# Local q, k and v projections with plain fp32 operands, one product each, in a two-layer attention kernel

### What is the reference?

```python
x = _layernorm(x + attention_with_lora(x))          # (32, 512, 256)
# light branch of the second block
h = _ln(x, ln_w, ln_b)
qkv = h @ Wqkv.T                                    # 256 -> 3 * 512
q, k, v = jnp.split(qkv, 3, axis=-1)                # 8 heads of 64, windows of 64 rows
sim = jnp.einsum('bhnid,bhnjd->bhnij', q, expand(k)) * SCALE
o = jnp.einsum('bhnij,bhnjd->bhnid', softmax(sim), expand(v))
light = o @ Wout.T
# heavy branch: 50 rounds of balancing scores, top-k, attention over 128 x 256 rows
x = _layernorm(x + light + heavy)
```

### What does the change do?

The rows `xlT` and the weights `wl` are kept once, in fp32. Each of the two chunks of a lp tile takes one fp32 matmul in place of three F32R matmuls. ScalarE writes `xlT` straight from the transpose in PSUM; its second copy into the high part (L613) and VectorE's subtraction for the low part (L763) are gone, and TensorE waits for ScalarE's copy of "xl 1" instead of VectorE's low part. The weights are loaded in place, with no split ahead of the first phase.

```diff
-            wl = sb1("wl", [P, 2, C, 3 * IN2], F32R); wlo = sb1("wlo", [P, M2, E])
+            wl = sb1("wl", [P, C, 3 * IN2]); wlo = sb1("wlo", [P, M2, E])
-            xlT = sb1("xlT", [P, 2, C, S], F32R)
+            xlT = sb1("xlT", [P, C, S])
...
                                         elif kind == "xl":
-                                            nc.scalar.activation(xl32[:, n, :], b, ACT.Identity,
-                                                                 bias=lnb[:, n:n + 1], scale=lnw[:, n:n + 1]).then_inc(c_act, 1)
-                                            act.wait_ge(*taken(f, name))
-                                            nc.scalar.activation(xlT[:, HI, n, :], xl32[:, n, :], ACT.Copy).then_inc(s_xhi, 1)
-                                            continue
+                                            ins = nc.scalar.activation(xlT[:, n, :], b, ACT.Identity,
+                                                                       bias=lnb[:, n:n + 1], scale=lnw[:, n:n + 1])
...
-                                    if "prev" in has and (m, k) in ((3, 3), (4, 0)):
-
-                                        n = m - 3
-                                        dve.wait_ge(s_xhi, 2 * prevs + n + 1)
-                                        nc.vector.tensor_tensor(xlT[:, LO, n, :], xl32[:, n, :], xlT[:, HI, n, :],
-                                                                ALU.subtract).then_inc(s_xlo, 1)
...
                                 elif kind == "lp" and n < 2 * M2:
-                                    pe.wait_ge(s_xlo, 2 * (prevs + 1))
+                                    pe.wait_ge(*taken(f, "xl 1"))
                                     for c in range(C):
-                                        ins = product(b, lambda part: wl[:, part, c, n * P:(n + 1) * P],
-                                                      lambda part: xlT[:, part, c, :], c == 0, c == C - 1)
+                                        ins = nc.tensor.matmul(b, wl[:, c, n * P:(n + 1) * P], xlT[:, c, :], start=c == 0, stop=c == C - 1)
                                 elif kind == "lp":
                                     t = n - 2 * M2
                                     for c in range(C):
-                                        ins = product(b, lambda part: xlT[:, part, c, t * P:(t + 1) * P],
-                                                      lambda part: wl[:, part, c, 2 * IN2:], c == 0, c == C - 1)
+                                        ins = nc.tensor.matmul(b, xlT[:, c, t * P:(t + 1) * P], wl[:, c, 2 * IN2:], start=c == 0, stop=c == C - 1)
```

More of the change, by code:

```diff
@@ L171, in block_kernel @@
         s_w = sem("s_w"); s_init = sem("s_init"); s_ident = sem("s_ident")
-        s_lora = sem("s_lora"); s_lora_used = sem("s_lora_used"); s_ready = sem("s_ready"); s_wl = sem("s_wl"); s_mask = sem("s_mask")
+        s_lora = sem("s_lora"); s_lora_used = sem("s_lora_used"); s_ready = sem("s_ready"); s_mask = sem("s_mask")
         step_sems = []
@@ L191, in block_kernel @@
         s_var = step_sem("s_var"); s_rstd = step_sem("s_rstd"); s_x1 = step_sem("s_x1"); s_xn = step_sem("s_xn")
-        s_xhi = step_sem("s_xhi"); s_xlo = step_sem("s_xlo")
         s_factor = step_sem("s_factor")
@@ L305, in block_kernel @@
             an = qkl[:, M2:M2 + 2, :].rearrange("p m (a e) -> p (m a) e", e=E)
-            xl32 = oT[:, 2:4, :]
             rsT = oT[0:2 * T, 1, 0:P]
             rms = xn
-            wl_in = probs[:, 0:6, :].rearrange("p n s -> p (n s)").rearrange("p (c e) -> p c e", c=C)
             y = x1; z = x1
@@ L329, in _ @@
                                                 pattern=[[0, 2], [1, 4], [0, WIN]], channel_multiplier=3).then_inc(s_mask, 1)
[L331 to L334, removed]
                 @block.sync
                 def _(sp):
-                    sp.dma_start(wl_in[:, :, 0:2 * IN2], l_qk.rearrange("(c p) e -> p c e", p=P)).then_inc(s_w, 16)
-                    sp.dma_start(wl_in[:, :, 2 * IN2:], l_v.rearrange("(c p) e -> p c e", p=P)).then_inc(s_w, 16)
+                    sp.dma_start(wl[:, :, 0:2 * IN2], l_qk.rearrange("(c p) e -> p c e", p=P)).then_inc(s_w, 16)
+                    sp.dma_start(wl[:, :, 2 * IN2:], l_v.rearrange("(c p) e -> p c e", p=P)).then_inc(s_w, 16)
                     sp.dma_start(wlo[:, :, :], l_out.rearrange("(c p) e -> p c e", p=P)).then_inc(s_w, 16)
@@ L351, in _ @@
                     dve.wait_ge(s_init, 8)
-                    dve.wait_ge(s_wl, 1)
-                    nc.vector.tensor_tensor(wl[:, LO, :, :], wl_in, wl[:, HI, :, :], ALU.subtract)
             def run(phases):
```

### Where does the old version spend its time?

The page is one execution under the profiler, slowest core; times in us unless marked ns, Lnnn a source line. Parts: engine busy times, 40 slices in busy tenths (PEclk is TensorE's granted clock), DMA queues, the critical chain, the costliest instruction groups (busy, mean ns, idle before and its releaser), DMA issues. The chain is left out here.

```text
span 4880.6 us, 76833 instructions
## 1 busy us (share of the span) xinstructions
PE 4339.8 (89%) x27192; PEld 2672.7 (55%) x27192; DVE 3103.3 (64%) x6175; ACT 2532.9 (52%) x5407; POOL 1289.9 (26%) x1367
## 2 busy tenths in 40 slices
PE   3799999999999999999999999999998529999998
PEld 1355555555555555555555555555554318888887
DVE  3566666666666666666666666666663466766665
ACT  0355555555555555555555555555566524444443
POOL 1022222222222222222222222222222114344433
PEclk8899999999999999999999999999999759999998
DMA  3222222121222212122211222211110011222221
GB/s 108 75 64 70 72 62 66 62 62 62 69 67 66 65 62 62 62 65 74 62 62 62 68 70 68 66 62 62 59 39 14 15 38 64 65 73 76 73 65 61
DMA packets 192662, 307.38 MB, mean 63 GB/s; under 512 B 40416, under 2 KB 80288, under 8 KB 192288
## 3 DMA queue, kind: packets, MB, share of 16 engines
q1 hardware_dynamic: 192288, 302.48, 19.8%
HBM read 182.52 MB, written 117.70 MB: 62 GB/s over the span
## 5 line engine op out<-in xcount | busy, mean ns | idle before, releaser
L695 DVE TENSOR_REDUCE nmax<-PS 128x2 f32<-128x1024 f32 x1024 | 1252.3, 1223 | 705.8 <-PE PS L950 705.4
L584 ACT ACTIVATE probs<-PS 128x1024 f32<-128x1024 f32 x1024 | 1048.0, 1023 | 565.8 <-PE PS L937 562.3
L531 POOL TENSOR_TENSOR pl_own<-pl_own,recl 128x768 f32<-128x768 f32 x192 | 281.5, 1466 | 1183.2 <-DVE recl L757 1183.2
L937 PE MATMUL PS<-qs,ks 50*128 50x512 f32 x2048 | 517.5, 502 | 28.8 <-ACT probs L584 25.8
L804 PE MATMUL PS<-probs,vx 128*17 128x512 f32 x4096 | 540.8, 600 | 0.0
L950 PE MATMUL PS<-ks,qs 48*128 48x512 f32 x2048 | 441.7, 426 | 65.2 <-DVE nmax L695 47.0
L563 ACT ACTIVATE pl_own<-PS,nml 128x256 f32<-128x256 f32 (+1 forms) x768 | 337.1, 450 | 111.0 <-DVE nml L706 64.5
L937 PEld LDWEIGHTS PS<-qs,ks 50*128 50x128 f32 x2048 | 192.4, 185 | 362.8 <-issue 255.5
L912 PE MATMUL PS<-qk,vl 128*64 128x256 f32 (+3 forms) x2560 | 229.0, 325 | 95.7 <-ACT qk L624 95.4
L912 PEld LDWEIGHTS PS<-qk,vl 128*64 128x64 f32 x2560 | 190.5, 139 | 216.8 <-ACT qk L624 192.3
L205 PE MATMUL PS<-xlT,wl 128*128 128x512 f32 x512 | 224.7, 439 | 68.1 <-DVE xlT L763 68.1
(11 more groups left out here) (232 smaller groups left out, 8977.0 us busy)
## 6 DMA issues: line engine op xcount, KB each, us to landing
parts_d<-parts SPq DMA_DIRECT2D x256, 256.0 KB, 2.0
qs<-parts_d SPq DMA_DIRECT2D x768, 64.0 KB, 2.2
ks<-parts_d SPq DMA_DIRECT2D x768, 64.0 KB, 2.2
xT_s<-in_xT_dram SPq DMA_DIRECT2D x32, 512.0 KB, 3.7
xn<-in_x_dram SPq DMA_DIRECT2D x32, 512.0 KB, 3.8
norm_d<-xn SPq DMA_DIRECT2D x32, 512.0 KB, 2.6
light_d<-x SPq DMA_DIRECT2D x32, 512.0 KB, 3.2
norm<-norm_d SPq DMA_DIRECT2D x32, 512.0 KB, 4.9
```

The costliest lines, as they stand in the source:

```text
L531: nc.gpsimd.tensor_tensor(wide, wide, recl[:, h, 0:3].rearrange("p (j a) -> p j a", a=1) .broadcast_to([P, 3, 2 * P]), ALU.mult).then_inc( ...
L584: nc.scalar.activation(probs[:, 2 * (n % 3):2 * (n % 3) + 2, :], PS[:, 2:4, :], ACT.Exp).then_inc(s_p, 1)
L695: nc.vector.reduce_max(top[:, u // 2 % 4, u % 2, :], PS[:, 0:2, :], AX.X, negate=True).then_inc(s_max, 1)
L937: ins = nc.tensor.matmul(PS[:, 2 + a, :], ks[par][rows, slot, t * P:(t + 1) * P], qs[par][rows, slot, :], start=True, stop=True)
```

### How fast was the old version?

| what | value |
|---|---|
| time, median of 3 runs | 4892.42 us (4885.9 to 4897.87) |
| the profiled execution's own time | 4882.3 us |
| its span | 4880.6 us |
| mean granted TensorE clock over the span | 0.965 |
| TensorE (PE) busy | 4339.8 us, 89% |
| VectorE (DVE) busy | 3103.3 us, 64% |
| ScalarE (ACT) busy | 2532.9 us, 52% |
| GpSimd (POOL) busy | 1289.9 us, 26% |

### Did it help?

Run time went up by 0.81%.

The changed kernel took 4930.7 us (median of 4 runs, 4924.18 to 4934.44) against 4889.16 us before (4885.37 to 4897.87) on the same chip: a ratio of 1.0081, 95% interval 1.0063 to 1.0099. It is slower by 41.5 us. The profiled execution of the kernel before took 4882.3 us, less than every other one of it, so a difference between two traces comes out larger than one between medians: 49.0 us here.

What follows compares the result with a forecast made beforehand. The prediction took TensorE to set the pace around the projection tiles, so tile time and one wait per phase count. It summed 123 - 68 - 20 - 5 to about +30 us or a little more: 4925 us, range 4875 to 4980 us.

Steps and rivals of the forecast that it cites:

- A tile is longer, fully exposed: Projection tiles on TensorE: fp32 takes 0.32 us more on each of 384 tiles, about +123 us, nearly all exposed.
- The wait for VectorE's low part goes: Ahead of each phase's projection tiles: TensorE's wait, 2.1 us a phase, hardly remains, -68 us.
- The low clock behind the wait: F32R matmuls after the long wait: 0.63 us instead of about 0.39 in part of the phases, estimated at -20 us.
- Relief of VectorE and ScalarE frees small waits: About 1 us and 0.6 us less work twice a phase on these engines frees small waits, perhaps 5 us.
- The other way, the low clock in nearly every phase and a faster kernel: Low clock follows nearly every phase's wait: about 2 us more relief each, near 4865 us; faster by over 0.3%: chance 0.13.

### Why was the prediction right?

The change made the kernel slower by 41.5 us (4889.16 to 4930.7 us) because one plain fp32 matmul holds TensorE longer than the three F32R matmuls that it replaces, and TensorE sets the pace where they stand. The removed wait pays back two thirds of that. Each is shown by a kernel of its own. With the wait alone taken away and as many F32R matmuls kept (they read the high part of the rows where they read the low part, so the values are wrong), the kernel took 4807.9 us, 87 us less than the 4895.0 us of the kernel before beside it; with plain fp32 alone and the wait kept, 5004.4 us, 109 us more.

- **A tile is longer, fully exposed, forecast +123 us: right in kind, a little small.** The forecast took 0.32 us per tile from an fp32 tile of the same shape elsewhere in the kernel, 1.91 us against 1.59 us. In the changed kernel single projection tiles took 1.91 us too. Where two tiles follow each other the difference is a little larger, 3.63 us against 2.95 us, and over a whole phase the medians give 0.336 us per tile: 129 us. Making just the four v tiles of each sequence fp32 cost 34 us (128 tiles, 0.26 us each by the medians of the runs; by that trace's median phase 0.325 us). The page FP8 and Floating Point Precision of the Trainium skill (TensorE Precision Notes) says that true FP32 takes four passes through the array, high and low parts in all their products. The trace agrees: 0.91 us for a chunk against 0.69 us for three F32R matmuls at 0.23 us each is a ratio of 1.31, near four to three.
- **The wait for VectorE's low part goes, -68 us: right.** TensorE waited 68.1 us for it before and 1.0 us for the rows after, and the stretch from the transposes to the first tile became shorter by 68.0 us.
- **The low clock behind the wait, an estimate of -20 us: right in kind, measured -15 us in the traces.** Before, between 300 and 3500 us, 10 of 27 phases had a stretch at a granted clock of 0.50 (1.2 GHz) beside their first tile, after TensorE had been idle for about 2.3 us, and their twelve tiles took 30.45 us where those of the other phases took 28.99 us; after, there were none. Accordingly the mean of that stretch grew by 113.4 us where its median gives 129 us. The runs with the wait alone taken away leave 87 - 68 = 19 us for this term; the executions that were not traced may have had more such stretches, which is not shown. The page TensorE: Matmul & The Clock Gate of the Trainium skill (Part 1) names the same two levels, 1.2 and 2.4 GHz, and puts the lower one down to an array that has been idle. The trace agrees on the levels, and on the fall only in part: most of the other 17 phases had the same idle time of 2.25 to 2.3 us and stayed at 1.00.
- **Relief of VectorE and ScalarE frees small waits, -5 us: nothing of it came on top.** TensorE's wait for the maxima of VectorE was 47.0 us before and after, its largest, for ScalarE, 95.4 us both times. Taking the wait alone away, with both engines' work kept, gave 87 us by the medians. Its trace, 76 us shorter than that of before, has small waits that no other trace has, 2.6 us for VectorE's row sums in five phases, and tiles that took about 4 us longer in all. The relief may keep such waits from arising; it frees none that was there.
- **The other way, the low clock in nearly every phase and a faster kernel: it did not happen.** It stood in 10 of those 27 phases. The price put on it, 2 us more in each phase, was too high as well: a stretch cost 1.5 us. In all 32 phases that is about 47 us, and 129 - 68 - 47 = +14 us would still have been a slower kernel.

So the forecast time of 4925 us was near the measured one. Against the traces the tile term was 6 us too small, the clock term 5 us and the relief term 5 us too large; all three errors go the same way, and none hid another. They lift the forecast sum of +30 us to +46 us, of the traces' +49.0 us. The medians differ by less, 41.5 us. The clock term was an estimate that had counted no phases, so its nearness is in part luck.

### What carries over to other kernels?

When fewer matmuls replace more, price them by the distance between the starts of a matmul of the same form in the same trace: "one product for three" was 0.91 us for 0.69 us here. Price a removed wait apart from it, with the clock behind it, since the two can be had separately: with plain fp32 in only the first two tiles of each phase, which bridges the time until the split is made, the kernel took 4825.5 us, 70 us less than before, where the change on all twelve tiles cost 41.5 us. Work taken from engines that have slack is worth little until some wait of the limiting engine ends on it: here 5 us were expected and none of TensorE's waits became shorter by it.

### What was not expected of the hardware?

The same wait does not bring the low clock each time. In the kernel before, a wait of 2.27 us was followed by 3.41 us at a granted clock of 0.50, and one of 2.26 us a phase earlier by tiles at full speed:

```profile
1996.65 0.47 PE L205 MATMUL PS<-xlT,wl 128*128 128x512 f32 x1 [2.26 <-DVE xlT L763]
1996.96 0.39 PE L206 MATMUL PS<-xlT,wl 128*128 128x512 f32 x1
```

Counts between 300 and 3500 us differ between kernels with nearly the same wait: 10 stretches before, 9 with fp32 v tiles (wait 67.7 us in all), 4 with all tiles fp32 and the wait kept (65.1 us). There is some order in them: in the trace before, one follows another after 232 or 348 us, two or three phases, and once after 116 us, one phase. Executions of one kernel differ too. Of the kernel before, three had a mean granted clock of 0.959 and spans of 4898.8 to 4899.9 us, three had 0.963 and 4884.0 to 4888.8 us, and the traced one had 0.965 and 4880.6 us. A different number of such stretches in each would explain it, but only one was traced, so that is not shown. What picks the phases stays open, and a forecast can only give this term a range.
